# Values in runs of one row half, half of the rotation in place, and the keys' bias row by TensorE, in a transformer block on eight cores

**Profile.** How to read it: one execution, slowest core, us unless ns; L and a number is a source line. 1 busy time by engine, 2 the same in 40 slices (tenths; PEclk the granted TensorE clock), 3 DMA queues, 4 the chain that set the end, 5 groups by cost and what they waited for, 6 DMA issues and landing times.

```text
span 2496.5 us, 45614 instructions; the slowest of 8 cores (2479.8 to 2496.5 us)
## 1 busy us (share of the span) xinstructions
PE 2221.9 (89%) x15192; PEld 1072.8 (43%) x15192; DVE 1182.2 (47%) x1762; ACT 1426.5 (57%) x1800; POOL 647.2 (26%) x524
## 2 busy tenths in 40 slices
PE   2799999989977989899997999999989698979998
PEld 1354444544433434344443454444434243434443
DVE  5455556654435652333433555556534575223343
ACT  5388888878743543222211888888898464312321
POOL 2344344443222211311233111212111121131231
PEclk9999999999998999999998999999999899999999
DMA  9411223345656653211294112121146575121132
GB/s 233 101 42 42 48 52 86 82 110 115 161 107 173 186 115 46 72 43 47 63 172 112 27 39 48 36 52 27 32 122 195 152 181 111 34 69 41 52 85 76
DMA packets 226878, 223.81 MB, mean 90 GB/s; under 512 B 157153, under 2 KB 175073, under 8 KB 226402
## 3 DMA queue, kind: packets, MB, share of 16 engines
q1 hardware_dynamic: 212594, 186.81, 29.2%
q0 software_dynamic: 13584, 33.57, 8.0%
q10 hardware_dynamic: 480, 0.53, 0.1%
HBM read 130.89 MB, written 50.09 MB: 72 GB/s over the span
## 4 chain that ended last, share of the span: by engine, by line
PE 75%; DVE 6%; DMA 5%; issue 5%; SPq 3%; ACT 3%; POOL 2%; DVEq 0%; ACTq 0%; POOLq 0%
PE ps L384 75%; SPq L946 1%; DMA R<-x 1%; ACT R L1030 1%; DMA D<-D 1%; DMA R<-WQK 1%; POOL R L492 1%; POOL R L493 1%; DVE R L1283 1%; SPq L708 1%; DVE nst_b L397 1%; SPq L729 1%; DVE ps L1259 1%; DVE nst_b L398 1%; ACT WQK L419 1%
## 5 line engine op out<-in xcount | busy, mean ns | idle before, releaser
L384 PE MATMUL ps<-R 64*128 64x512 bf16 (+2 forms) x9368 | 1645.1, 378 | 142.3 <-ACT R L1091 21.5
L1030 ACT ACTIVATE R<-ps 128x1024 bf16<-128x1024 f32 x1024 | 1018.9, 1024 | 240.4 <-PE ps L384 220.4
L384 PEld LDWEIGHTS ps<-R 64*128 64x128 bf16 (+2 forms) x9368 | 684.4, 96 | 957.1 <-issue 510.0
L384 PE MATMUL ps<-R,WQK 64*128 64x512 bf16 (+1 forms) x2112 | 375.0, 383 | 18.3 <-DVE R L1157 9.0
L384 PE MATMUL ps<-WVO,R 64*128 64x256 bf16 (+3 forms) x2488 | 287.2, 303 | 72.8 <-DMA R<-R 48.4
L1203 DVE RECIPROCAL D<-D 128x512 f32<-128x512 f32 x64 | 214.4, 3350 | 193.5 <-DMA D<-D 193.5
L409 ACT ACTIVATE nst_m<-nst_m,sm 128x1 f32<-128x1 f32 x128 | 37.4, 292 | 422.7 <-DVE nst_m L403 422.7
L384 PE MATMUL ps<-R,D 128*128 128x512 bf16 x1024 | 237.4, 386 | 32.1 <-DMA D<-D 21.4
L492 POOL TENSOR_TENSOR R<-R 128x512 bf16<-128x512 f32 x64 | 92.0, 1437 | 620.3 <-DVE R L1157 617.0
L384 PEld LDWEIGHTS ps<-WVO,R 64*128 64x128 bf16 (+1 forms) x2488 | 161.7, 96 | 169.3 <-issue 90.6
L1091 ACT ACTIVATE R<-ps 128x512 bf16<-128x512 f32 x128 | 76.2, 596 | 212.0 <-PE ps L384 142.7
(11 more groups left out here) (111 smaller groups left out, 1309.9 us busy)
## 6 DMA issues: line engine op xcount, KB each, us to landing
R<-x SPq DMA_DIRECT2D x54, 512.0 KB, 4.8
R<-R SPq DMA_DIRECT2D x512, 32.0 KB, 1.9
D<-D SPq DMA_DIRECT2D x128, 128.0 KB, 2.3
xscr<-R SPq DMA_DIRECT2D x32, 512.0 KB, 3.3
R<-xscr SPq DMA_DIRECT2D x24, 512.0 KB, 4.6
out<-R SPq DMA_DIRECT2D x24, 512.0 KB, 3.3
WQK<-x SPq DMA_DIRECT2D x10, 512.0 KB, 3.8
x1scr<-WQK SPq DMA_DIRECT2D x10, 512.0 KB, 4.1
```

What stands on the lines that cost most here:

```text
L384: return t.matmul(out, lhsT, rhs, start=start, stop=stop, skip_group_check=True, **kw)
L1030: sc.activation(out=P(n * 16 + kt), in_=PS[kt % 2][:, :], func=AF.Exp, scale=0.125).then_inc(ex.sem, ex.up((seq, n, kt)))
```

**Timings so far.**

| | before |
|---|---|
| median time | 2503.14 us |
| the profiled execution: time | 2498.01 us |
| its span (slowest core; the others 2479.8 to 2489.8) | 2496.5 us |
| granted TensorE clock, mean (of the eight cores) | 0.971 to 0.975 |
| PE busy | 2221.9 us (89%) |
| ScalarE busy | 1426.5 us (57%) |
| VectorE busy | 1182.2 us (47%) |
| GpSimd busy | 647.2 us (26%) |
| chain that ended last: PE / DVE / DMA / issue / SP queue | 75% / 6% / 5% / 5% / 3% |
| exponentials of stage a (L1030), 1024 of them, mean | 1.024 us |
| rotation on GpSimd (L492, L493), mean | 1.437, 1.587 us |

**Reference program.**

```python
x = x + L0_attn_a(ln(x), w_q, w_k, w_v, w_o)      # 16 heads of 64, rotary q and k, softmax
x = x + ffn(ln(x))                                # complex product by G1 (x) G2, plus bias
x = x + L0_attn_b(ln(x), Wqkv, bqkv, Wproj, bproj, gamma)  # one head of 1024
x = x + ffn(ln(x))

# rotation in attn_a
out_r = tr * cos - ti * sin
out_i = tr * sin + ti * cos
# attn_b
attn = einsum('bqd,bkd->bqk', q, k) / sqrt(1024)
mask = where(same 128-block, gamma**(i-j) for i>=j else 0, 1)
out = softmax(attn * mask) @ v
return out @ Wproj + bproj
```

**Patch.** The values halves are taken in runs: `HALVES` lists 32 halves in nine runs of one row arrangement (before: the arrangement changed inside each of the 16 blocks), and only the first of a run waits for the half before it; `ORDER` is rewritten. In the rotation GpSimd writes the subtracted half into its place directly, for both pairs, as soon as the first two products are there, and the added half alone goes through staging and four DMAs. The bias row: a column of weights is made by TensorE once, spread to `wtrow`, and each stripe's query projection has a ninth group of 8 matmuls that gives `trow`; `tred` and the way through DRAM are gone. GpSimd makes the diagonal blocks of the next stripe before it works on the present one. The last step's values are normalized in buffers of their own, and this is put behind the first tiles of stage f; the first query projection of stage b is spread over the last four rounds of stage f.

```diff
@@ ORDER, new tables
-    "rv": {2: "SAFFF", 3: "SFFF", 4: "SFFA", 5: "SAFAF", 6: "SAFA", 7: "SAFAF", 8: "SAFA", 9: "SAFAF", 10: "SAAAA",
-           11: "SAAAA", 12: "SAAA", 13: "SAAFF", 14: "SAFF", 15: "SAFFF", 16: "SFAA", 17: "SAAA"},
+    "rv": {2: "SAFFF", 3: "SFFF", 4: "SFFA", 5: "SAFFA", 6: "SAFA", 7: "SAFFA", 8: "SAFA", 9: "SAFFA", 10: "SAAA",
+           11: "SAAAA", 12: "SAAA", 13: "SAFFA", 14: "SAFF", 15: "SFAFF", 16: "SAAF", 17: "SAAAA"},
...
+RUNS = [(0, 1), (0, 1, 2, 3), (2, 3, 4, 5), (4, 5, 6, 7), (6, 7, 8, 9), (8, 9, 10, 11), (10, 11, 12, 13, 14),
+        (12, 13, 14, 15), (15,)]
+HALVES = [(kt, r % 2, k == 0) for r, run in enumerate(RUNS) for k, kt in enumerate(run)]
+DONE = [max(i for i, h in enumerate(HALVES) if h[0] == kt) for kt in range(16)]
@@ buffers of the last step
+        CS = [C4, C5, SW]
+        CL = [R2f[:, 2048 + i * 512:2560 + i * 512] for i in range(3)]
+        def cbuf(n):
+            return CL if n == NSTEP - 1 else CS
@@ def pool_rope
+            g.wait_ge(r_mul.sem, r_mul.at((seq, i)))
+            if u[0] == "k" and u[1] >= 2:
+                g.wait_ge(sc_m.sem, sc_m.at((seq, 8 * (u[1] - 1) - 1, 15)))
+            for pp in range(2):
+                r = g.tensor_tensor(out=rdst(u, pp, ALLR), in0=rope_t(0), in1=rope_t(1), op=ALU.subtract)
+            r.then_inc(r_sub.sem, r_sub.up((seq, i)))
+            if no >= 2:
+                g.wait_ge(rdma[par].sem, rdma[par].at((rope_keys[no - 2], 3)))
             g.wait_ge(uv.sem, uv.at((seq, i)))
-            if no >= 2:
-                g.wait_ge(rdma[par].sem, rdma[par].at((rope_keys[no - 2], 7)))
-            g.tensor_tensor(out=stage(par, 0), in0=rope_t(0), in1=rope_t(1), op=ALU.subtract)
@@ def sp_rope
-            for h in range(4):
-                for part in range(2):
...
+            for b, (pp, o) in enumerate(((0, 32), (1, 0), (0, 96), (1, 64))):
+                sy.dma_start(out=rdst(units[seq][i][2], pp, slice(o, o + 32)),
+                             in_=stage(par, 1)[b * 32:(b + 1) * 32, :]).then_inc(
+                    rdma[par].sem, rdma[par].up(((seq, i), b)))
@@ def dve_rope
             if no:
-                v.wait_ge(r_add.sem, r_add.at(rope_keys[no - 1]))
+                v.wait_ge(r_sub.sem, r_sub.at(rope_keys[no - 1]))
             v.wait_ge(un.sem, un.at((seq, i)))
             v.tensor_tensor(out=rope_t(0), in0=bank(b0), in1=cs, op=ALU.mult)
+            v.tensor_tensor(out=rope_t(1), in0=bank(b1), in1=sn, op=ALU.mult).then_inc(r_mul.sem, r_mul.up((seq, i)))
+            if no:
+                v.wait_ge(r_add.sem, r_add.at(rope_keys[no - 1]))
             v.tensor_tensor(out=rope_t(2), in0=bank(b0), in1=sn, op=ALU.mult)
-            v.tensor_tensor(out=rope_t(1), in0=bank(b1), in1=sn, op=ALU.mult)
@@ def pe_av
+            kt, swapped, first = HALVES[i]
...
+            elif first:
+                t.wait_ge(av_m.sem, av_m.at((seq, n, i - 1)))
+            if all(h[0] < kt for h in HALVES[:i]):
                 t.wait_ge(ex.sem, ex.at((seq, n, kt)))
-            swapped = (kt + half) % 2
@@ def act_a
-                        sc.wait_ge(av_m.sem, av_m.at((seq, pk // 16, pk % 16)))
+                        sc.wait_ge(av_m.sem, av_m.at((seq, pk // 16, DONE[pk % 16])))
@@ def act_f
-                        sc.wait_ge(y_done.sem, y_done.at((seq, NSTEP - 1)))
+                        sc.wait_ge(y_done.sem, y_done.at((seq, NSTEP - 2)))
...
-                        sc.wait_ge(tc_v.sem, tc_v.at((seq, j - 1)))
@@ def dve_f
-            def tred(j):
...
-                v.scalar_tensor_tensor(out=PS[3][:, :], in0=xh3, scalar=1.0, in1=wtrow, op0=ALU.mult, op1=ALU.mult,
-                                       accum_out=tcol[:, j:j + 1]).then_inc(tc_v.sem, tc_v.up((seq, j)))
...
+                if i == 3:
+                    dve_recip(v, seq, NSTEP - 1)
+                    dve_y(v, seq, NSTEP - 1)
+                if seq == 0 and i == 4:
+                    dve_bias(v)
+                if seq == 0 and i == 6:
+                    dve_wcol(v)
@@ def dve_a
+            if seq:
+                for i in range(2):
+                    v.wait_ge(xf_ld[i].sem, xf_ld[i].at((seq, i)))
+                    norm_stats(v, ("n2", seq, i), 2 + i, ringF(i))
@@ def pe_f
-            t.wait_ge(x1_v.sem, x1_v.at((seq, NT - 1)))
-            t.wait_ge(x2_v.sem, x2_v.at((seq, NT - 1)))
-            t.wait_ge(tc_v.sem, tc_v.at((seq, NT - 1)))
...
-            pe_qprime(t, seq, 0)
+                    if i >= NT:
+                        for et in (2 * (i - NT), 2 * (i - NT) + 1) + ((8,) if i == NT + 3 else ()):
+                            pe_qprime(t, seq, 0, et)
@@ def pe_qprime
+            for c in range(8):
+                w = R0[:, c * 1024 + et * 128:c * 1024 + (et + 1) * 128] if et < 8 else wtrow[:, c * 128:(c + 1) * 128]
+                r = mm(t, bank(6 + et % 2), w, x3T(c, s * 512, (s + 1) * 512), c == 0, c == 7)
@@ def pool_b
+            pool_diag(g, seq, 0)
+            for t in range(3):
+                pool_const(g, seq, t)
             for s in range(4):
-                g.wait_ge(t_ld.sem, t_ld.at((seq, s)))
...
+                if s < 3:
+                    pool_diag(g, seq, s + 1)
```

More of the change, by code:

```diff
@@ L199, in rope_t, with rdst @@
             return R6[:, i * 512:(i + 1) * 512]
+        def rdst(u, pp, rows):
+            a, b = u[2] * 512, (u[2] + 1) * 512
+            return kbuf(u[1], pp, rows, a, b) if u[0] == "k" else qy(2 * u[1] + pp, rows, a, b)
         def stage(par, i):
@@ L591, in pool_late_loads @@
             if seq == 0:
+                et = n - 24
+                g.dma_start(out=R0[:, et * 1024:(et + 1) * 1024], in_=bqT_d[et]).then_inc(wbq_ld.sem, wbq_ld.up(et))
                 for u in (2 * (n - 24) + 4, 2 * (n - 24) + 5):
@@ L630, in pool_f @@
         def pool_f(g, seq):
[L631 to L635, removed]
             g.wait_ge(fb_ld.sem, fb_ld.at(seq))
@@ L662, in pool_const, with pool_diag @@
                 cb_add.sem, cb_add.up((seq, t)))
+        def pool_diag(g, seq, s):
+            g.wait_ge(qp_a.sem, qp_a.at((seq, s, 8)))
+            if s:
+                g.wait_ge(mk_v.sem, mk_v.at((seq, s - 1, 3)))
+            for j in range(4):
+                r = g.tensor_tensor(out=Dm[:, j * 128:(j + 1) * 128], in0=mm1, in1=trow[:, j * 128:(j + 1) * 128],
+                                    op=ALU.mult)
+            r.then_inc(d_blk.sem, d_blk.up((seq, s)))
         def pool_b(g, seq):
+            pool_diag(g, seq, 0)
+            for t in range(3):
+                pool_const(g, seq, t)
             for s in range(4):
-                g.wait_ge(t_ld.sem, t_ld.at((seq, s)))
[L667 to L676, removed]
+                if s < 3:
+                    pool_diag(g, seq, s + 1)
+                elif seq == 0:
                     pool_const(g, seq, 13)
@@ L735, in sp_swap @@
                 sy.wait_ge(y_done.sem, y_done.at((seq, n - 1)))
-            sy.dma_start(out=SW[0:64, :], in_=C4[64:128, :]).then_inc(swp.sem, swp.up((seq, n, 0)))
-            sy.dma_start(out=SW[64:128, :], in_=C5[0:64, :]).then_inc(swp.sem, swp.up((seq, n, 1)))
+            c4, c5, sw = cbuf(n)
+            sy.dma_start(out=sw[0:64, :], in_=c4[64:128, :]).then_inc(swp.sem, swp.up((seq, n, 0)))
+            sy.dma_start(out=sw[64:128, :], in_=c5[0:64, :]).then_inc(swp.sem, swp.up((seq, n, 1)))
         def sp_a(sy, seq):
@@ L777, in sp_a @@
                     sp_unit_out(sy, steps[n][0])
+                if seq == 1 and n == 26:
+                    sy.dma_start(out=fbrow, in_=AP(bffn_d.tensor, 0, [[0, 128], [1, E]])).then_inc(
+                        fb_ld.sem, fb_ld.up(1))
                 if n == 26 + 2 * (1 - seq):
@@ L810, in sp_ffn_load @@
                 key = (seq, nrope[seq][-1 - k])
-                sy.wait_ge(rdma[rope_no[key] % 2].sem, rdma[rope_no[key] % 2].at((key, 7)))
+                sy.wait_ge(rdma[rope_no[key] % 2].sem, rdma[rope_no[key] % 2].at((key, 3)))
             sy.dma_start(out=Mff[:, v * 2048:(v + 1) * 2048], in_=mtscr[v]).then_inc(m_ld.sem, m_ld.up((seq, v)))
@@ L855, in sp_f @@
                 sp_ffn_load(sy, seq, 2)
-            sy.wait_ge(nap_g.sem, nap_g.at(15))
-            sy.dma_start(out=fbrow, in_=AP(bffn_d.tensor, 0, [[0, 128], [1, E]])).then_inc(fb_ld.sem, fb_ld.up(seq))
+                sy.wait_ge(nap_g.sem, nap_g.at(15))
+                sy.dma_start(out=fbrow, in_=AP(bffn_d.tensor, 0, [[0, 128], [1, E]])).then_inc(fb_ld.sem, fb_ld.up(0))
             if seq == 0:
@@ L884, in sp_f @@
                     sy.wait_ge(nap.sem, nap.at(("n3", seq, j)))
-                    if seq == 0 and j == 0:
-                        sy.wait_ge(sm_m.sem, sm_m.at("c"))
+                    if seq == 0 and j == 8:
+                        sy.wait_ge(sm_m.sem, sm_m.at("wt"))
                     sy.dma_start_transpose(
@@ L901, in sp_f @@
                 sy.dma_start(out=wtscr[:, :], in_=wtrow).then_inc(cw_st.sem, cw_st.up("wt"))
[L902 to L910, removed]
```

(132 more changed lines are left out.)

88 lines of the change are left out of this document (28 added, 60 removed).

**Forecast.** TensorE was taken to set the pace in the attention steps, with ScalarE's 16.4 us plus normalizations the next bound. Gains of 61 + 28 + 21.5 - 10 + 10 + 8, about 118 us, gave 2385 us, range 2325 to 2445.

**Outcome.** The kernel now needs 6.4% less time.

The changed kernel takes 2342.25 us (median of 4 runs) against 2503.3 us (4 runs; 2503.14 above is the median of three of them); the ratio is 0.936, 95% interval 0.934 to 0.9385.

What follows compares the result with a forecast made beforehand.

Steps and rivals of the forecast that it cites:

- the waits at changes of the row half in the values matmuls: Attention steps (stage a): TensorE sets the pace and loses about 2.4 us a step, one wait per key block; runs halve the changes.
- ScalarE as the next bound: Attention steps: ScalarE's 16.4 us plus normalizations becomes the next bound, so 1.0 us a step counted, 61 us over 61 steps.
- The rotation: Starts of the sequences, PE waiting 54 us for rotated tiles: half written in place, four transfers instead of eight, saves 10 us.
- The first query projection: End of the middle stage: 64 of 80 matmuls ran last, now fill gaps between last tiles; saves 14 us a sequence, 28.
- Mask blocks and bias row: Mask blocks a stripe ahead remove the 21.5 us wait for masked exponentials; the bias row's extra matmuls cost 10 us.
- The beginning of stage f: Middle stages' beginning: separate buffers for the last step shorten it, part of 21.4 us; saves 8 us.
- The way to a slower end: Attention steps: values kept for runs hold back exponentials' buffers, scores wait; 1.5 us more over 64 steps, 2542 us; slower: chance 0.04.

**Why the direction and range were right, and where the working was wrong.**

**The main cause: the waits at changes of the row half in the values matmuls.** A wait stood inside each of the 16 key blocks of a step. The forecast took stage a as bound by TensorE, losing 2.4 us a step there (its own two stretches, 5.4 against 3.7 us and 2.7 against 1.7, give 2.7). That was right: by the starts of the exponentials on core 1 an undisturbed step with rotation took 18.20 us before and 16.01 after. With the 16 changes and their waits put back into the changed kernel, and nothing else touched, it took 2449.7 us instead of 2342.3, 107 us more. That is no share of the 161 us gained, since the new order of scores, values and fills stayed and suits the old arrangement badly: stage a was then 28.5 us longer than before the change. In that run the same 32 matmuls took 5.16 us instead of 3.85, about 0.33 us for a change with a values pair directly ahead, and a step 18.48 us instead of 16.08. A change behind two unrelated pairs cost nothing, so the wait for the pair before is what costs.

The two halves of the array (rows 0-63 and 64-127) add into the same PSUM bank in turn, and that is what the waits guard. The Trainium skill, TensorEngine Tiling (Array Packing), Restrictions and Gotchas, states this: different row tiles cannot access the same PSUM bank at the same time, and software must see to it. The runs here show the price of doing so, not what would happen without the wait.

**ScalarE as the next bound: a step that failed, though its sum came near.** The forecast gave a step 1.0 us, not 2.4, because 16 exponentials of 1.024 us need 16.4 us; that made 61 us over 61 steps. Stage a gained 72 us on core 1, 83 by the medians of the eight cores. That this is near 61 is luck, as two errors cancel. First, the bound was not there: an undisturbed step with rotation gained 2.2 us and ended at 16.01, below 16.4, and TensorE has no idle time above 0.15 us in such a step, so it still sets the pace. ScalarE needs less than the sum of its durations, as one exponential begins before the last ends: in the three steps without fills 30 of them took 28.19 us, 0.94 each, and there, at 14.98 us a step, TensorE did wait for ScalarE. Second, not all steps are undisturbed: 18 of the 48 with rotation took more than 16.4 us, up to 24.7, so that these 48 took 59 us less in all on core 1, 1.2 each. What came up under them is the rotation's chain, told next; the step of 24.7 us holds a wait of 5.9 us for it.

**The rotation, forecast at 10 us in the starts of the sequences: a term missing for stage a.** The starts themselves became 5.8 us shorter on core 1. In the changed kernel with the rotation of before the time is 2406.5 us, 64 us slower. On core 1 38.8 us of it lay in stage a (51 by the medians of the eight cores) and 10.5 in the starts. The forecast looked for waits in the kernel before and found few in stage a, since its steps were long enough to cover the chain: transfers issued, softmax sums across, reciprocal, rotation, free bank. Once a step is 2 us shorter this chain is the next bound. In stage a on core 1 PE (TensorE) waited 4.4 us for the rotation's last product before the change and 28.7 after, and only 2.5 with the waits of the values put back, when the steps were long again; in the first stage a the granted clock was 0.99, 0.96 and 0.99. With runs and the new order alone in the kernel before, PE waited 85.3 us for the rotation's last product in the whole kernel, against 24.9 before and 30.2 with everything, and only about 40 us were gained. The trace before the change could have told it: a queue that issues eight transfers in 5.19 us, on the same queue as the two that a later reciprocal needs. That the four transfers less did it, rather than the earlier subtraction or the order of the products, is argued, not shown.

**The first query projection, forecast at 28 us: another step that failed.** It was counted as saved in full, 64 matmuls a sequence, because it stood at the end. Moved work saves only the idle time that it fills. PE's gaps between the last tiles before the change were 7.7 us in the first sequence. With the projection behind stage f again the kernel took 2345.3 us, 3 us more, and the trace shows 4.4 and 4.8 us more in the stages f of the two sequences: 9 us, not 28.

**Mask blocks and bias row, forecast at 21.5 less 10 us: about right.** PE's wait for masked exponentials fell from 21.5 to 1.6 us on the slowest cores, and the stages b on core 1 are 16.1 us shorter. In the first sequence's stage b on core 1 PE's idle time fell from 14.6 to 5.1 us, while its busy time rose by only 0.9 us for 24 more matmuls, as the granted clock was 1.00 and not 0.98; together that is the 8.6 us measured. That the blocks a stripe ahead did it, rather than the bias row's way without DRAM, is not shown.

**The beginning of stage f, forecast at 8 us from buffers of their own for the last step: right in sign, cause open.** On core 1 PE's wait for the first additions fell from 14.1 to 3.1 us in the first sequence, and the wait for the first transposed tile from 17.2 to 12.0 in the second. With the last step's reciprocal and product ahead of the first tile again, the time changed by nothing that can be measured, and the wait in the first sequence only from 3.1 to 6.8 us. In the kernel before, the store of the last weight tile ahead of it took 8.1 us, in that experiment 2.2; the eight weight tiles that GpSimd loaded at that moment are loaded earlier now. That they slowed the store is argued, not shown.

Altogether stages f gained 47 us on core 1: 36.9 of idle time (30.7 to 6.9 and 35.2 to 22.1 us), and 10 of busy time, while the granted clock rose from 0.96 to 1.00 and from 0.92 to 0.96. Of the 23.8 us in the first sequence 11.0 are the start, about 6.7 the gaps between the last tiles and about 4 the first part of the wait for masked exponentials, which began before the stretch ended. With runs and order alone PE waited 4.92 us once, and its granted clock was 0.50, that is 1.2 GHz, for the next 6 us. The Trainium skill, TensorE: Matmul & The Clock Gate, section What's actually happening, says of this that "the default state is throttled, and activity releases the throttle"; the trace agrees.

**The way to a slower end, 1.5 us more a step because runs hold exponentials' buffers:** it didn't come. ScalarE's idle time ahead of the exponentials until TensorE was ready fell from 220.4 to 145.2 us on the slowest cores.

The experiments do not add up: putting the waits back costs 107 us, the old rotation 64, the old order 21 to 31, together more than the 161 us of everything, and mostly in stage a, which gained only 72 on core 1. Without one of the three, a step is bound by what that one had cured, and part of what the other two give is lost.

**What to carry to other kernels.**

When a step is shortened, look for the chain that stands just under it, here the one through the transfer queue, the reciprocal and the rotation to the free bank, and size the gain with that chain as the bound. A sum of an engine's durations is no such bound where one instruction begins before the last ends; look for a stretch in which others wait for it. Work moved into a gap saves the gap, not the work: add up the idle times ahead of the rows there. Where matmuls on two halves of the array add into one bank, let each half keep the bank for several matmuls and put unrelated matmuls ahead of each change.

**What the runs showed of the hardware.**

- A change of the row half into the same bank, with a wait for the matmul before, costs about 0.33 us directly behind it (5.16 against 3.85 us with four more of them), 0.11 us with one unrelated pair between (0.94 against 0.83 us for three pairs), and nothing with two between (0.83 us).
- Exponentials of 128x1024 that last 1.024 us each follow one another at 0.94 us (30 in 28.19 us).
- After 4.92 us of waiting in a busy stage TensorE ran at a granted clock of 0.50 for 6 us, so by estimate the wait cost some 8 us.
